# Mixture of experts inside a four-layer kernel: the router moved into the dense part, weights in 72 pieces, block outputs scattered to token order

**Profile.** The page is one execution under the profiler, slowest core; times in us unless marked ns, Lnnn a source line. Parts: engine busy times, 40 slices in busy tenths (PEclk is TensorE's granted clock), DMA queues, the critical chain, the costliest instruction groups (busy, mean ns, idle before and its releaser), DMA issues. The chain is left out here.

```text
span 1547.3 us, 35430 instructions
## 1 busy us (share of the span) xinstructions
PE 1254.4 (81%) x12272; PEld 934.2 (60%) x12273; DVE 976.6 (63%) x2096; ACT 797.2 (52%) x1998; POOL 248.9 (16%) x258
## 2 busy tenths in 40 slices
PE   3978679823687699998048999999999999996686
PEld 2645445523677588887025777777777777763465
DVE  5844454375565354544466777777677677765998
ACT  2465256431675344443035555555555555565985
POOL 1154224341800000000710000000000000000133
PEclk9999879955799799999559999999999999997888
DMA  5011201132753555553340000000000000001000
GB/s 173 4 44 36 90 24 35 35 119 75 223 169 96 218 225 216 219 220 144 92 151 5 11 12 12 10 10 20 10 10 10 10 10 0 1 1 58 1 25 25
DMA packets 53301, 110.14 MB, mean 71 GB/s; under 512 B 5594, under 2 KB 32356, under 8 KB 52724
## 3 DMA queue, kind: packets, MB, share of 16 engines
q1 hardware_dynamic: 50148, 101.73, 19.7%
q0 software_dynamic: 3072, 7.34, 1.5%
HBM read 50.76 MB, written 14.68 MB: 42 GB/s over the span
## 5 line engine op out<-in xcount | busy, mean ns | idle before, releaser
L1819 ACT ACTIVATE a_pT<-psum 125x336 f32<-125x336 f32 x256 | 115.2, 450 | 144.8 <-PE psum L1734 144.6
L1868 DVE TENSOR_REDUCE a_max<-psum 112x2 f32<-112x750 f32 x128 | 119.7, 936 | 65.2 <-PE psum L1723 65.2
L1811 ACT ACTIVATE a_p<-psum,a_max 112x375 f32<-112x375 f32 x256 | 146.6, 573 | 8.0 <-DVE a_max L1868 6.9
L1437 ACT ACTIVATE m_xn<-psum,m_b 128x128 f32<-128x128 f32 x280 | 80.0, 368 | 126.8 <-PE psum L1371 122.6
L1734 PE MATMUL psum<-ident,a_p 112*125 112x112 f32 x768 | 137.0, 287 | 6.1 <-DVE a_p L1878 4.6
L1734 PEld LDWEIGHTS psum<-ident,a_p 112*125 112x125 f32 x768 | 110.0, 187 | 36.1 <-DVE a_p L1878 7.6
L1878 DVE TENSOR_SCALAR a_p<-a_p,a_recips 112x375 f32<-112x375 f32 x256 | 112.2, 440 | 5.0
L1748 PE MATMUL psum<-a_pT,a_v 125*64 125x112 f32 x1536 | 101.7, 267 | 0.0
L802 ACT ACTIVATE a0h_p<-psum 125x896 f32<-125x896 f32 x96 | 86.2, 923 | 28.4 <-PE psum L892 28.0
L1804 ACT ACTIVATE a_kT_hi<-psum 128x375 f16<-128x375 f32 x128 | 62.2, 486 | 73.4 <-PE psum L1706 73.4
L1650 POOL TENSOR_TENSOR a_base<-xs,a_bo 112x256 f32<-112x256 f32 x16 | 13.7, 857 | 529.5 <-DVE xs L1895 529.5
(11 more groups left out here) (302 smaller groups left out, 3778.9 us busy)
## 6 DMA issues: line engine op xcount, KB each, us to landing
m_raw<-m_w_in SPq DMA_DIRECT2D x36, 512.0 KB, 4.1
m_raw<-m_w_hi SPq DMA_DIRECT2D x18, 512.0 KB, 2.9
m_raw<-m_w_lo SPq DMA_DIRECT2D x18, 512.0 KB, 3.6
xT_hi<-m_w_hi SPq DMA_DIRECT2D x17, 512.0 KB, 2.9
xT_lo<-m_w_lo SPq DMA_DIRECT2D x17, 512.0 KB, 3.6
a0h_vb<-a_v SPq DMA_DIRECT2D x16, 421.9 KB
a0kv_ctx<-ctx_in SPq DMA_DIRECT2D x16, 375.0 KB, 7.6
a_ctx<-ctx_in SPq DMA_DIRECT2D x16, 375.0 KB, 3.0
```

The costliest lines, as they stand in the source:

```text
L1437: last = nc.scalar.activation(br[half][:, f * P:(f + 1) * P], psum[:, 2 * u + half, f * P:(f + 1) * P], ACT.Relu, bias=m.b1[:, e, half * H ...
L1811: nc.scalar.activation(pf[h % P_BUFS][:, :], psum[0:NQ, h % 4, 0:NK], ACT.Exp, bias=neg_max[h // 2 % 4][:, h % 2:h % 2 + 1], accum_out=sum ...
L1819: nc.scalar.activation(pT[h % T_BUFS][:, :], ps_pt, ACT.Copy).then_inc(s["p_out"], 1)
L1868: v.tensor_reduce(neg_max[h // 2 % 4][:, :], psum[0:NQ, first:first + 2, 0:NK], AX.X, ALU.max, negate=True).then_inc(s["max"], 1)
```

**Starting point.**

- time, median of 3 runs: 1551.67 us (1550.2 to 1553.57)
- time of the profiled execution: 1549.26 us
- its span: 1547.3 us
- mean granted TensorE clock: 0.901 of full speed
- TensorE matmul, busy: 1254.4 us (81%)
- VectorE, busy: 976.6 us (63%)
- ScalarE, busy: 797.2 us (52%)
- GpSimd, busy: 248.9 us (16%)

**Reference program.**

```python
x = x + _L0_ffn_ref(_layernorm(x), ...)

def _hybrid_moe(x, Wr, br, Wg, bg, W1, b1, W2, b2, D1, d1b, D2, d2b):   # E = 8, TOP_K = 2, FF = 1024, D = 256
    t = x.reshape(-1, d)                                                # 1792 tokens
    rp = softmax(x @ Wr + br)                                           # 2 shares: experts, dense part
    gp = softmax(t @ Wg + bg)
    vals, idx = top_k(gp, TOP_K)
    vals = vals / sum(vals)
    cw = zeros((T, E)).at[arange(T)[:, None], idx].add(vals)
    h = relu(einsum('td,edf->tef', t, W1) + b1)
    eo = einsum('tef,efd->ted', h, W2) + b2
    moe = einsum('te,ted->td', cw, eo).reshape(b, s, d)
    dense = relu(x @ D1 + d1b) @ D2 + d2b
    return rp[..., 0:1] * moe + rp[..., 1:2] * dense
```

**Change tried.**

- The router has no block of its own. Its products run in the experts' block ahead of the dense part, and its VectorE chain is cut into stages that stand between the first eight splits and the first seven dense tiles. Its buffers lie in the place that the seventh expert's weights take later, its sums in the PSUM banks 6 and 7.
- The weights come in 72 pieces of 256 KB through four raw buffers of half the size, one piece beside each dense tile. The last expert's first-layer pieces are split before the last "down" and its second-layer pieces after it.
- A token's row carries one more word, the number of its place in the output. VectorE copies this word for each block twice, and GpSimd scatters each block's output by it; unused rows go to a spare row 0. After the blocks, eight direct loads fetch the outputs in token order.

The core of the diff:

```diff
+PIECE, RAWS = QUARTER // 2, 4
+E_PIECES = 8
 INTEGER = 1.5 * 2.0 ** 23
 CB = 4
...
-        g.zeros = sbuf(g, stack, "zeros", [P, D])
+        g.zeros = sbuf(g, stack, "zeros", [P, D + 1])
...
-        m.rows = nc.dram_tensor("m_rows", (BLOCKS * P, D), F32).ap()
-        m.outs = nc.dram_tensor("m_outs", (BLOCKS * P, D), F32).ap()
-        m.xn = sbuf(g, here, "m_xn", [P, BATCH, D])
...
+        m.raw_all = sbuf(g, here, "m_raw", [P, RAWS * PIECE])
+        m.raw = [m.raw_all[:, i * PIECE:(i + 1) * PIECE] for i in range(RAWS)]
...
+        first = []
+        for n in range(RAWS):
+            first.append(Named())
+            first[n].sem, first[n].loads = m.raw_loaded[n], [piece_load(g, m, n)]
+        r = router_buffers(g, m)
+        layernorm(g, ln, r.s_w, *first, s_ahead, keep=m.xn[0:NQ, :, 0:D], measured=True)
+        experts(g, m, r)
+def piece_load(g, m, n):
+    e, i = m.order[n // E_PIECES][0], n % E_PIECES
+    raw, half = m.raw[n % RAWS], i % 2
+    if i < E_PIECES // 2:
+        return raw, g.w["m_w1"][e][i // 2 * P:(i // 2 + 1) * P, half * PIECE:(half + 1) * PIECE]
+    rows, i = PIECE // D * P, i - E_PIECES // 2
+    return raw.rearrange("p (k n) -> p k n", n=D), g.w["m_w2"][e][i * rows:(i + 1) * rows, :].rearrange("(k p) n -> p k n", p=P)
...
+    PLACE, ROOM = E - 2, QUARTER
+    regions = [t[:, PLACE, :].bitcast(F32) for t in (*m.w1, *m.w2)]
...
+    r.ps = psum[0:NQ, 6, 0:BATCH * RW].rearrange("p (b n) -> p b n", n=RW)
+    r.ps_place, r.ps_count = (psum[0:NQ, 7, i * BATCH * E:(i + 1) * BATCH * E].rearrange("p (b e) -> p b e", e=E)
+                              for i in range(2))
...
+def router_products(g, pe, r):
+    pe.wait_ge(r.s_split, 2)
+    with pe.Fori(0, BATCH // 2) as turn:
+        for u in range(2):
+            b = turn * 2 + u
+            n = 0
+            for x, wt in products(g.xT, r.wr):
+                for k in range(DK):
+                    last = g.nc.tensor.matmul(r.ps[:, b, :], x[:, k, bass.ds(b * NQ, NQ)], wt[:, k, :],
+                                              start=n == 0, stop=n == 3 * DK - 1)
+                    n += 1
+            last.then_inc(r.s_mm, 1)
+def router_counts(g, pe, r):
+    pe.wait_ge(r.s_rank, 4)
+    pe.wait_ge(r.s_chosen, 1)
+    flat = r.chosen.rearrange("p b e -> p (b e)")
+    for i, t in enumerate((r.earlier, r.ones)):
+        g.nc.tensor.matmul(g.psum[0:NQ, 7, i * BATCH * E:(i + 1) * BATCH * E], t, flat, start=True,
+                           stop=True).then_inc(r.s_counts, 1)
...
+    def logits(self):
+        r, v, step = self.r, self.v, self.step
+        self.dve.wait_ge(r.s_mm, BATCH)
+        step(v.scalar_tensor_tensor(r.lg, r.ps, UNSCALE, r.br.unsqueeze(1).broadcast_to([NQ, BATCH, 2 + E]),
+                                    ALU.mult, ALU.add))
+        for i, c in enumerate(self.groups):
+            step(v.tensor_reduce(r.top[:, :, i], r.lg[:, :, c], AX.X, ALU.max))
+        for i, c in enumerate(self.groups):
+            step(v.tensor_tensor(r.lg[:, :, c], r.lg[:, :, c], self.wide(r.top[:, :, i], c.stop - c.start), ALU.subtract))
...
+    def positions(self):
+        m, r, v, step = self.m, self.r, self.v, self.step
+        step(v.tensor_tensor(r.starts, self.end, r.blocks, ALU.subtract))
+        step(v.tensor_scalar(r.starts, r.starts, float(P), None, ALU.mult))
+        step(v.tensor_tensor(r.place, r.place, r.starts.unsqueeze(1).broadcast_to([NQ, BATCH, E]), ALU.add))
+        for onehot, out in zip((r.first, r.second), m.pos):
+            step(v.tensor_tensor(r.work, onehot, r.place, ALU.mult))
+            step(v.tensor_reduce(r.pos, r.work, AX.X, ALU.add))
+            step(v.tensor_copy(out[:, :], r.pos))
+        self.dve.sem_inc(r.s_placed, 1)
...
+        xb = [flat[:, 2 * i * D:2 * i * D + D + 1] for i in range(2)]
+        br = [room(4 + 2 * i, 2) for i in range(2)]
         b2 = room(8, E)
-        fetched = [room(i, 1)[0:NQ, :] for i in range(4)]
+        number = m.xn[0:NQ, :, D:D + 1].bitcast(mybir.dt.uint32)
+        dests = flat[:, D + 4:D + 4 + BLOCKS].bitcast(mybir.dt.uint32)
+        dest = [flat[:, D + 64 + i:D + 65 + i].bitcast(mybir.dt.uint32) for i in range(2)]
+        gathered = m.w1[0][0:NQ, :, :].rearrange("p e n -> p (e n)").bitcast(F32).rearrange(
+            "p (k b d) -> p k b d", k=TOP, d=D)
         xbT = [pair(g, tmp, f"m_xbT{u}", [P, DK, P]) for u in range(2)]
-        s["fetched"] = [g.sem(f"m_fetched{i}") for i in range(4)]
-        own = [[m.raw[part][:, :].bitcast(F16) for part in range(2)],
-               [g.xT[part][:, :, :].rearrange("p k t -> p (k t)")[:, 0:2 * QUARTER] for part in range(2)]]
+        s["fetched"] = [g.sem(f"m_fetched{c}") for c in range(CHUNKS)]
+        own = [[g.xT[part][:, :, :].rearrange("p k t -> p (k t)")[:, 0:2 * QUARTER] for part in range(2)],
+               [m.raw_all[:, part * QUARTER:(part + 1) * QUARTER].bitcast(F16) for part in range(2)]]
...
-        beside = {2 * i: 4 + i for i in range(N_QUARTERS - 8)}
+        beside = {i: E_PIECES + i for i in range(N_PIECES - 2 * E_PIECES)}
 
...
+                for n in range(RAWS, N_PIECES):
+                    sp.wait_ge(s["w_lo"], n - RAWS + 1)
+                    dst, src = piece_load(g, m, n)
+                    sp.dma_start(dst, src).then_inc(m.raw_loaded[n % RAWS], 16)
 
...
+                    sp.wait_ge(s["b_x_lo"], j + 1)
+                    rows_load(j + 2, u)
+                    sp.wait_ge(s["b_up"], 2 * j + 2)
+                    own_load(j + 2, u)
 
...
+                sp.wait_ge(r.s_tabled, 1)
+                sp.wait_ge(s["w_lo"], N_PIECES - E_PIECES // 2)
+                own_load(0, 0)
+                sp.wait_ge(s["w_lo"], N_PIECES)
+                own_load(1, 1)
 
...
+                body(BLOCKS - 3, 0)
+                for u in range(2):
+                    sp.wait_ge(s["stored"][u], 16 * ((BLOCKS + 1 - u) // 2))
+                for c in range(CHUNKS):
+                    some = slice(c * CB, (c + 1) * CB)
+                    for k in range(TOP):
+                        tokens = m.outs[1 + k * TOK:1 + (k + 1) * TOK, :].rearrange("(q b) d -> q b d", b=BATCH)
+                        sp.dma_start(gathered[:, k, some, :], tokens[:, some, :]).then_inc(s["fetched"][c], 16)
 
             @block.gpsimd
             def _(pool):
+                router_constants(g, nc.gpsimd, r)
                 pool.wait_ge(m.zeroed, 16)
-                for b in range(BATCH):
-                    for k in range(TOP):
+                pool.wait_ge(r.s_placed, 1)
+                for k in range(TOP):
+                    wait(pool, s["scattered"], k * BATCH * 16)
+                    nc.gpsimd.iota(number, pattern=[[1, BATCH]], base=1 + k * TOK, channel_multiplier=BATCH,
+                                   allow_small_or_imprecise_dtypes=True).then_inc(s["numbered"], 1)
+                    pool.wait_ge(s["numbered"], k + 1)
+                    for b in range(BATCH):
                         nc.gpsimd.indirect_dma_start(m.rows, bass.IndirectOffsetOnAxis(m.pos[k][:, b:b + 1], 0),
                                                      m.xn[0:NQ, b, :], None).then_inc(s["scattered"], 16)
 
-                for u in range(2):
-                    pool.wait_ge(s["stored"][u], 16 * ((BLOCKS + 1 - u) // 2))
-                for b in range(BATCH):
-                    for k in range(TOP):
-                        i = (TOP * b + k) % 4
-                        wait(pool, s["combined"], TOP * b + k - 3)
-                        nc.gpsimd.indirect_dma_start(fetched[i], None, m.outs,
-                                                     bass.IndirectOffsetOnAxis(m.pos[k][:, b:b + 1], 0)
-                                                     ).then_inc(s["fetched"][i], 16)
-                for i in range(4):
-                    pool.wait_ge(s["fetched"][i], 16 * (TOP * BATCH // 4))
+                for j in range(BLOCKS):
+                    u = j % 2
+                    wait(pool, s["stored"][1 - u], 16 * ((j + 1 - (1 - u)) // 2))
+                    pool.wait_ge(s["b_out"], j + 1)
+                    nc.gpsimd.indirect_dma_start(m.outs, bass.IndirectOffsetOnAxis(dest[u][:, :], 0), out_t[u][:, :],
+                                                 None).then_inc(s["stored"][u], 16)
 
...
+                router_products(g, pe, r)
+                pe.wait_ge(s["w_lo"], E_PIECES // 2)
                 for n in range(len(dense) + FT):
+                    if n == UP_BANKS:
+                        router_counts(g, pe, r)
...
                     e = expert_of(pe, j)
+                    if isinstance(j, int) and j == 0:
+                        pe.wait_ge(s["w_lo"], N_PIECES)
+                        pe.wait_ge(s["biased"], BATCH)
                     pe.wait_ge(s["b_lo"], 2 * j + 2)
...
-                pe.wait_ge(s["w_lo"], N_QUARTERS)
-                pe.wait_ge(s["biased"], BATCH)
+                pe.wait_ge(s["h_hi"], len(dense))
+                pe.wait_ge(r.s_tabled, 1)
...
```

(194 more changed lines are left out.)

186 lines of the change are left out of this document (12 added, 174 removed).

**Outcome.** Run time went down by 3.3%.

| | before | after |
|---|---|---|
| time, median of 4 runs | 1551.35 us (1550.2 to 1553.57) | 1501.08 us (1499.29 to 1502.23) |
| ratio, 95% interval | | 0.967 (0.9658 to 0.9682) |
| span of the profiled execution | 1547.3 us | 1499.9 us |
| mean granted TensorE clock | 0.901 | 0.914 |

The account below looks back on a forecast made before the run. Three serial stretches were taken to bound the mixture layer: router before weight splits, gap before blocks, gather paced by 32 indirect loads. Terms -14 - 8 - 9 + 4 = -27 us gave 1525 us, with 1512 to 1538 us 8 times in 10.

Parts of the forecast that it names:

- Router beside the first splits: Start of the dense part: eight pieces split while the router's chain runs; first "down" near 388, 14 us earlier.
- The dense part keeps its pace of 1.5 us per "down": Dense part on TensorE: the 64 "downs" keep the same pace of 1.5 us each.
- The gap ahead of the blocks shrinks by 8 us: Between last "down" and block work: about 8 us less; block 1 still waits for last pieces and its copy.
- The end is bound by VectorE and gains 9 us: Gather of outputs: bound by VectorE instead of 32 indirect loads, near 30 us instead of 39, 9 us less.
- The extra word delays each block, 4 us in all: Blocks: extra word copy, about 0.15 us, ahead of the transposed low part; about 4 us over 35 blocks.
- The strongest case for a slower kernel: Blocks: indirect store and two copies delay each by 1 us or more, 35 us, giving 1556 us; slower 0.04.

**Why the prediction missed: the direction was right, the gain twice as large.**

The forecast was 1525 us with 1512 to 1538 as its range; the time is 1501.1 us, 50.3 us under before instead of 26 or 27. The main cause of the outcome is that four raw buffers of half the size come back sooner than two, which is worth 22 us; a shorter fetch of the outputs and the earlier start make up the rest. Each of the three was put back alone on the changed kernel. With the weights again in 36 pieces of 512 KB through two raw buffers it took 22 us more, with 32 indirect loads in place of eight direct ones 17 us more, with the router ahead of the weights 11 us more, and with all three put back it took 1551.3 us, the time before. Between the profiled executions the gain is 47.4 us where 27 were forecast, and 15.2 of the 20.4 us between them lie in one term that the forecast put at nothing, the pace of the dense part.

**Router beside the first splits: right.** The forecast put the first "down" 14 us earlier, since the router's chain of VectorE steps stays and only the idle time of the other engines returns. It starts 16.4 us earlier (385.4 instead of 401.8 us). The router alone put first again moves it back by 11.8 us, the quarters of 512 KB alone by 3.9.

**The dense part keeps its pace of 1.5 us per "down": wrong, and the step that failed.** The dense part has 64 tiles, each with an "up" and, eight tiles later, a "down". The downs take 82.8 us instead of 98.0, 1.29 us each instead of 1.53. The forecast had kept the pace of before and had no term for the raw buffers, though the change rebuilds them. Before, they held the dense part up. A buffer is filled by a load, read by ScalarE for the high part, then by VectorE for the low part, and only then can the next load for it start. The time of this turn, divided by the tiles that all buffers serve in it, bounds the pace. Worked out from the traces:

| kernel | load, issue to landing | high + low part | buffers | tiles per load | turn, us per tile at least | measured, over 48 tiles with a split | splits that waited for their load | measured, us per down, all 64 |
|---|---|---|---|---|---|---|---|---|
| before, 512 KB | 4.0 us | 1.06 + 1.23 | 2 | 2 | 6.3 / 4 = 1.57 | 1.74 | 11 of 24 | 1.53 |
| after, but 512 KB again | 4.1 us | 1.06 + 1.23 | 2 | 2 | 6.4 / 4 = 1.60 | 1.89 | 12 of 25 | 1.60 |
| after, 256 KB | 3.6 us | 0.63 + 0.69 | 4 | 1 | 4.9 / 4 = 1.23 | 1.49 | 6 of 51 | 1.29 |
| after, but two buffers | 2.8 us | 0.63 + 0.69 | 2 | 1 | 4.1 / 2 = 2.06 | 2.20 | 50 of 52 | 1.98 |

The turn counts no waiting, so it is a lower bound, and it has to be held against the pace where splits stand, not against the mean of all 64 downs: the last 16 have no split beside them, so that the nearness of 1.57 to 1.53 and of 1.23 to 1.29 is in part chance. With two buffers of 256 KB the turn is the limit: nearly every split waits for its load. With 512 KB about half of them do, before for 9.9 us in all. After, the waits come to 2.6 us, and the turn is not what sets the pace any more: from 385.4 to 451.6 us TensorE is busy for 61.7 of 66.2 us and ScalarE for 58.0.

The turn sum was there to be made before the change: 4.0 us of landing and two mean durations. TensorE does not stop at each late load. The first down of a group of eight waits for VectorE's low part of the tile just ahead of it, and all of the delay shows there: before, TensorE is idle six times for 2.3 to 2.6 us and once for 0.7, after, seven times for 0.5 to 1.2. Who was waited for during the downs of before (us, times, longest), and one such hole with what stands ahead of it:

```profile
PE psum L1341 <- DVE m_w_lo L1455: 14.6, 6, 2.6
...
ACT m_w_hi L1405 <- DMA m_raw<-m_w_in: 9.9, 11, 1.5
```

```profile
439.91 0.35 PE L1323 MATMUL psum<-xT_hi,m_w_lo 128*128 128x224 f16 x2
...
440.10 1.06 ACT L1405 ACTIVATE m_w_hi<-m_raw 128x1024 f16<-128x1024 f32 x1 [1.14 <-DMA m_raw<-m_w_in]
...
441.19 1.23 DVE L1455 SCALAR_TENSOR_TENSOR m_w_lo<-m_raw,m_w_hi 128x1024 f16<-128x1024 f32 x1 [0.86 <-ACT m_w_hi L1405]
...
442.33 0.69 DVE L1471 TENSOR_TENSOR m_h_lo<-m_hr,m_h_hi 128x224 f16<-128x224 f32 x2
...
442.81 0.29 PE L1341 MATMUL psum<-m_w_hi,m_h_hi 128*112 128x256 f16 x1 [2.35 <-DVE m_w_lo L1455]
...
444.04 0.58 PE L1323 MATMUL psum<-xT_hi,m_w_lo 128*128 128x224 f16 x2
```

ScalarE waits 1.14 us for the load, the splits take 1.06 and 1.23 us, the tile's own parts queue behind them, and TensorE stands still for 2.35 us. (The profile names the weights' low part as the releaser; the code waits for the tile's, which VectorE makes right behind it.)

The clock pays as well. In these two rows of before (stretch, its length, busy us of PE, PEld, DVE, ACT, POOL, granted clock, DMA share, GB/s) TensorE is idle for 2.4 us in 14 and the granted clock is 0.87, a mixture of the levels of 2.4 and 1.2 GHz. The level of 1.2 GHz comes right behind a hole, as in the rows above, where the same pair of matmuls takes 0.35 us ahead of it and 0.58 us behind it. Of the six holes before, four were followed by it. After, with 0.9 and 1.6 us idle in 14, it stays at 1.00:

```profile
444.00:458.00 14.00, 11.60 (x96) 10.95 (x95) 9.04 (x17) 9.85 (x20) 0.00 (x0) 0.87 0.51 151
458.00:472.00 14.00, 11.68 (x98) 11.13 (x97) 9.37 (x17) 9.85 (x20) 0.00 (x0) 0.87 0.49 149
```

```profile
444.00:458.00 14.00, 13.08 (x128) 12.74 (x127) 10.85 (x24) 11.06 (x29) 0.00 (x0) 1.00 0.53 165
```

```profile
428.00:442.00 14.00, 12.40 (x120) 11.85 (x119) 12.69 (x28) 13.36 (x33) 0.74 (x1) 1.00 0.76 223
```

In the second of these stretches of after ScalarE is busy for 13.36 of 14 us, so there the pace has all but met an engine.

Of the 15.2 us, 9.0 are less idle time of TensorE and 6.2 shorter busy time at the higher clock. Two runs separate the buffers from the instructions. With two of the four buffers taken away, instructions as small as after gave downs of 126.5 us and 1557.2 us in all. With four buffers and two pieces beside every second tile, ScalarE and VectorE were held for as long in a row as by a quarter, and the kernel took 1506.3 us, only 4.5 us more, with downs of 86.4 us. So the loads under way at a time count, and the length and the spacing of the splits count for little. Quarters of 512 KB through four buffers, which would need twice the memory, were not tried.

The Trainium skill, page "DMA: Bandwidth & Descriptors", section "Rules for kernel authors", names 1 MiB and more per DMA for maximum bandwidth and advises to coalesce small transfers. This case does not contradict the cost of a transfer (256 KB took 2.8 us and 512 KB 4.0 us with two buffers, so the half costs more than half), but here the halves win, 168 against 128 GB/s of weights over the downs, with more of them under way at a time in the same bytes of buffer: an estimate from the number of loads, their landing time and the length of the downs is 2.3 loads (53 x 3.6 / 82.8) against 1.0 (24 x 4.0 / 98.0).

**The gap ahead of the blocks shrinks by 8 us: right, 7.0 measured** (16.2 to 9.2 us). The first block product now waits for the copy of its expert's weights, 6.3 us.

**The end is bound by VectorE and gains 9 us: right in kind, short in size.** It gains 13.1 us, and with the 32 indirect loads back it takes 47.0 us again. The new end was foreseen well (30 us, 31.5 measured). The old one was taken as 39 us, the pace of the 32 indirect loads alone; from the last block product to the last sum it was 44.6 us, with the last store ahead and the last landing behind. A page's figure for it: the Trainium skill, page "DMA: Bandwidth & Descriptors", section "Anatomy of one DMA — SWDGE (gpsimd) path", gives about 2.0 us fixed and 436 bytes per ns, an estimate of 2.3 us for a block's 128 KB; the trace agrees if the time is counted from the end of GpSimd's instruction of 0.96 us, with a wait of 2.41 us behind each of the last scattered stores; from its start it is 3.4 us.

**The extra word delays each block, 4 us in all: right in kind, 3 us measured.** In the same 180 us of running blocks, first of before and then of after, the waits of TensorE for the transposed low part (us, times, longest) are:

```profile
PE psum L1371 <- DVE m_xbT_lo L1485: 1.8, 9, 0.3
```

```profile
PE psum L1420 <- DVE m_xbT_lo L1570: 7.5, 30, 0.4
```

Every block waits now. The word was never taken out alone, so the cause is read from these waits. Over all blocks TensorE stands idle for 10.6 instead of 7.6 us, 3 us more. Its busy time is 1.7 us shorter (205.6 instead of 207.2), and in the first 24 us the granted clock is 0.85 instead of 0.81, so the stretch grows by 1.4 us only (214.8 to 216.2). The strongest case for a slower kernel, that each block's indirect store of 1 us and its landing would delay the block by 1 us or more, did not come: in those 180 us GpSimd stood waiting for the next block's output for 153 us.

Not foreseen: the stretch behind the mixture layer is 2.9 us longer. The next layer's first product with the low part of its query weights starts 28.3 us after the last sum has begun, instead of 24.9. The shorter end does not explain it: with the 32 indirect loads back and the end at 47.0 us this stretch is 776.3 us, the longest of all. In the three kernels with 36 loads of 512 KB, before among them, it is 772 to 773 us, in the others 774 to 776; the cause stays open.

**What to carry to other kernels.**

When a change alters the size or number of buffers that are used in turn, work out the turn first: landing time plus every reader's time, divided by the tiles that all buffers serve in a turn. Compare this with the pace in the trace over the tiles that do use a buffer, and count how many readers wait for their load. Where the two are near and the readers wait, the buffers hold the pace up, and cutting the same bytes into more buffers can move it, here from 1.89 to 1.49 us a tile with all else kept, until an engine is full. Where few readers wait, as in the changed kernel, a near sum says nothing. And take a stretch that is to be replaced from the last instruction before it to the last one in it, not as the sum of its busy rows.

**What the runs showed of the hardware that was not expected.**

During the downs of before, TensorE ran at 1.2 GHz behind four of its six idle times of 2.3 to 2.6 us. At the same place of the changed kernel its idle times were at most 1.2 us, and the granted clock stayed at 1.00 from 389 us to the last down. The share of idle time in a stretch does not give its clock: with 2.4 us idle in 14 it was 0.87, but with 2.8 us idle, in this row of before, 0.97.

```profile
430.00:444.00 14.00, 11.20 (x104) 10.81 (x105) 10.08 (x20) 11.04 (x22) 0.00 (x0) 0.97 0.55 157
```

The 9.0 us of waits removed from the downs came with another 6.2 us of shorter busy time. Two executions whose dense part is the same took 82.8 and 86.5 us for it, so differences under 4 us between stretches of single executions say little.
